# Adaptive-norm attention and expert layer on one core: loads and pads reordered at the start, five banks for the first maxima, sums inverted on 128 partitions, weights split in quarters

## Chip, cores and metric

The kernel runs on one core of a Trainium2 chip. The metric is the device time of one execution in microseconds.

## The reference

Input x is 4 batches of 1024 rows of 128 channels, in float32. Cut to its frame (h is a normalized x with a shift and scale per batch, drawn from a small conditioning vector; ga and gb are gates per batch):

```python
h = _layernorm(x) * (1 + ca) + sa
x = x + ga * attn(h)          # 16 heads of 8: softmax(q k^T) times v, v scaled per head; then Wproj
h = _layernorm(x) * (1 + cb) + sb
x = x + gb * ffn(h)           # W_in, top 2 of 8 experts (128 -> 512 -> 128, relu), W_out
```

The factor on v comes from a small network on the means of q and k (four terms of 16 inputs).

## The kernel before

**Units and cycles.** Attention is cut into 32 units: a group of four heads of one batch against one half (512) of the queries. A unit takes eight cycles, one for each 128 keys.

**Scores twice.** Per unit, the scores are computed once with queries on the partitions, only to take each query's maximum (the "max" fills, VectorE's reduction at L813), and once with keys on the partitions, for the exponential that ScalarE writes into the tile `probs` (L693, from `quad` at L703). The maxima run LEAD = 12 cycles ahead: cycle -12 starts unit 0's, cycle -4 unit 1's. When a unit's 32 reductions are done they are folded (L821), split on GpSimd into a high and a low part (L1083 to L1086), transposed on TensorE ("mturn", L672), copied to `mrows` by ScalarE and stored by SP into two spare rows of Q (`max_rows`, L337), so that the second score product already has the maximum subtracted. Q and K carry each value as a rounded part and a rest, in 24 of 32 rows a head; the other rows ("pads") are zeros and ones, which SP writes to the DRAM copies of q and k from 16 partitions of `probs` (`store_pads`, L317: 512, 128 and 384 KB a batch). For that reason ScalarE waits for `pads_stored0` and `pads_stored` at cycle 0 before its first exponential.

**PSUM.** Banks 0 to 2 take the A pieces (maxima and a few others, drained by VectorE), 3 to 5 the B pieces (exponentials, transposes, up projections, drained by ScalarE), 6 the down projections, 7 the product of probabilities and V (`pv`).

**Order.** Every engine runs one program written out by hand over the same cycles, counted from c = -12; `order(c)` and `EXTRA` say which piece stands where, and semaphores count what is filled and drained. So a wait holds everything behind it on its engine. SP issues all DMAs; ahead of the cycles it loads x, stores q and k of batch 0 with their pads, loads group 0, then 33 small weights, then the pads of batches 1 to 3. Group w's Q and K are loaded by `load_group(w)` into one of four buffers.

**Per half** (8 of 512 rows each), once its four units are done, the second stage runs between the other cycles: SP loads the softmax sums into `den` and the unnormalized outputs into `oc` (r = 1), VectorE inverts `den` (L907, r = 3), TensorE spreads the inverses over 8 rows a head by a product with the selector `sel` ("p_den", L589, r = 4), VectorE multiplies `oc` by it (L884), then projection (L596, r = 5), normalization, transposes, W_in, logits (L612), routing. The experts' up and down projections (L467 to L469) follow, one up and one down of 512 columns each cycle.

**Expert weights.** GpSimd splits each expert's two matrices (128 x 1024 together) into a rounded part and a rest (`split_expert`, L1117 and L1118) in cycles 3 to 38, and SP stores both to DRAM, behind a wait for the split.

Of the kernel before, what the change touches and what calls it, by code (L numbers as in the profile page):

```python
# [6 lines left out]
F32 = mybir.dt.float32  # L7
# [15 lines left out]
HT = HALF // P  # L23
CH = DM // P
STRIP = 32
PARTS = 3 * HD
VW = HD + 1
EPS = 1e-5
# [83 lines left out]
for c in range(-LEAD, LAST):  # L112
    for piece in order(c):
# [9 lines left out]
        elif piece[0] not in ("pv", "down"):  # L123
            B_AT[piece] = len(B_AT)
A_SLOTS, B_SLOTS = 3, 3
MAX_HEADS = ((0, 1), (2, 3))
EXP_HEADS = ((2, 3), (0, 1))

# [23 lines left out]
def build(nc, a, out):  # L152
    with ExitStack() as ctx:
        def sb(name, shape, dt=F32):
            return ctx.enter_context(nc.sbuf_tensor(name, shape, dt))
# [34 lines left out]
        bpsi2_bc = sb("bpsi2_bc", [MB, HD]); mix_bc = sb("mix_bc", [MB, T])  # L190
        temp_bc = sb("temp_bc", [MB, 1]); gamma_col = sb("gamma_col", [MB, 1])

        ident = sb("ident", [P, P]); rev = sb("rev", [P, E]); root = sb("root", [P, B * NT]); sel = sb("sel", [H, H, HD])
        siluT = sb("siluT", [P, B])
        mod_col = sb("mod_col", [P, 4, B])
        gate_bc = sb("gate_bc", [P, 2, B * C])
# [30 lines left out]
        w_hi = sb("w_hi", [P, 2, DM + CH * C], F32R); w_lo = sb("w_lo", [P, 2, DM + CH * C], F32R)  # L227
        route_bc = sb("route_bc", [P, 2, HALF])

        oc = sb("oc", [P, HALF]); den = sb("den", [H, HALF])  # L230
        xg = sb("xg", [P, HT, C]); x1 = sb("x1", [P, 2, HT, C])
        xn = sb("xn", [P, HT, C]); h2T = sb("h2T", [P, HALF])
        gt0 = x1[:, :, :, :].rearrange("p i t c -> p (i t c)")
# [17 lines left out]
        def bank(i):  # L251
            return ps[:, i, :]

        def a_bank(key):
            return bank(A_AT[key] % A_SLOTS)

        def b_bank(key):
            return bank(A_SLOTS + B_AT[key] % B_SLOTS)
# [44 lines left out]
        def _(sp):  # L303
# [8 lines left out]
            def store_pads(b):  # L312

                heads = slice(H * b, H * (b + 1))
                for dst, src in ((q_dram[heads, PARTS:STRIP, :], zeros), (k_dram[heads, PARTS:PARTS + 2, :], ones),
                                 (k_dram[heads, PARTS + 2:STRIP, :], zeros)):
                    sp.dma_start(dst, src.unsqueeze(1).broadcast_to([H, dst.shape[1], N])).then_inc(sig("pads_stored" if b else "pads_stored0"), 16)  # L317
# [53 lines left out]
            for r in range(2):  # L371
                sp.wait_ge(sig("hi_ready"), 2 * r + 2)
                sp.wait_ge(sig("lo_ready"), 2 * r + 2)
                store_qk(0, r)
            load_group(0)
            sp.wait_ge(sig("blocks_zero"), 3)
            for dst, src in loads:
                sp.dma_start(dst, src).then_inc(sig("loaded"), 16)  # L378
            for b in range(1, B):
                store_pads(b)  # L380

            for c in range(-LEAD, LAST):
                if (c + LEAD + 8) % PER == 0:
                    w = (c + LEAD + 8) // PER
                    if w < UNITS:
                        load_group(w)
                for b in range(1, B):
                    for r in range(2):
                        if c == qk_cycle(b, 2 * r + 1) + 2:
                            sp.wait_ge(sig("qk_split"), 4 * (b - 1) + 2 * r + 2)  # L390
                            store_qk(b, r)
                if c == KA["kmean"] + 1:
                    sp.wait_ge(sig("b_drained"), B_AT["kmean",] + 1)
                    sp.dma_start(mean_dram[:, :, :].rearrange("r b c -> b r c"), qkm[:, :].rearrange("b (r c) -> b r c", r=2)).then_inc(sig("means_stored"), 16)
                    sp.wait_ge(sig("means_stored"), 16)
                    for r in range(2):
                        sp.dma_start(qk[:, r * HD:(r + 1) * HD], mean_dram[r].rearrange("b (h d) -> (b h) d", d=HD)).then_inc(sig("qk_means"), 16)
                if c == KA["kout"] + 3:
                    sp.wait_ge(sig("fac_ready"), 1)
                    sp.dma_start(fac_dram[:, :], fac[:, :]).then_inc(sig("fac_stored"), 16)  # L400
                    sp.wait_ge(sig("fac_stored"), 16)
                    for b in range(B):
                        sp.dma_start(vfac[:, b:b + 1], fac_dram[b * H:(b + 1) * H, :].rearrange("h (d o) -> (h d) o", o=1)).then_inc(sig("fac_loaded"), 16)
                if c % PER == PER - 2 and 0 <= (c + 2) // PER < UNITS:
                    max_rows((c + 2) // PER)
                for e in range(E):
                    if c == split_cycle(e):
                        if e >= 2:
                            sp.wait_ge(sig("w_split"), e - 1)
                        sp.dma_start(w_raw[:, e % 2, 0:DM], a["L0_ffn_W1"][e]).then_inc(sig(f"raw_loaded{e % 2}"), 16)  # L410
                        sp.dma_start(w_raw[:, e % 2, DM:].rearrange("p (c d) -> p c d", d=C), a["L0_ffn_W2"][e].rearrange("(c p) d -> p c d", p=P)).then_inc(sig(f"raw_loaded{e % 2}"), 16)
                    if c == split_cycle(e) + 4:
                        sp.wait_ge(sig("w_split"), e + 1)
                        for i, src in enumerate((w_hi, w_lo)):
                            sp.dma_start(w_dram[e, i], src[:, e % 2, :].bitcast(F32)).then_inc(sig(f"w_stored{e % 2}"), 16)
                if c >= PER and c % PER == 0 and c // PER - 1 < UNITS:
                    w = c // PER - 1
                    sp.wait_ge(sig("o_moved"), w + 1)
                    sp.dma_start(o_dram[w].rearrange("j r n -> (j r) n"), oT[:, w % 2, :]).then_inc(sig(f"o_stored{w % 2}"), 16)
                for h in range(HALVES):  # L420
                    r = c - half_start(h)
                    if r == -12:
                        if h:
                            sp.wait_ge(sig("a_drained"), A_AT["p_proj", h - 1] + 1)
                        sp.dma_start(xg[:, :, :], a["L0_attn_x"][h // 2][HALF * (h % 2):HALF * (h % 2 + 1)].rearrange("(t p) c -> p t c", p=P)).then_inc(sig("xg_loaded"), 16)
                    if r == R["load"]:
                        for p in range(2):
                            sp.wait_ge(sig(f"o_stored{p}"), 16 * NG // 2 * (h + 1))
                        if h:
                            sp.wait_ge(sig("a_filled"), A_AT["p_proj", h - 1] + 1)  # L430
                        o_h = o_dram[NG * h:NG * (h + 1)].rearrange("w j r n -> (w j) r n")
                        sp.dma_start(den[:, :], o_h[:, HD, :]).then_inc(sig("sums_loaded"), 16)
                        sp.dma_start(oc[:, :], o_h[:, 0:HD, :]).then_inc(sig("o_loaded"), 16)
                    if r == R["rturn"] + 1:
                        sp.wait_ge(sig("b_drained"), B_AT["p_rturn", h] + 1)
                        if h >= 2:
                            for p in range(2):
                                sp.wait_ge(sig(f"route_loaded{p}"), 16 * E // 2 * (h - 1))
                        sp.dma_start(route_dram[h % 2], routeT[:, :]).then_inc(sig("route_stored"), 16)
                    if c == FIRST_UP + DOWN_AFTER + (h + 1) * E * CH + 2:  # L440
                        sp.wait_ge(sig("y_ready"), h + 1)
                        sp.dma_start(out[h // 2][HALF * (h % 2):HALF * (h % 2 + 1)].rearrange("(t p) c -> p t c", p=P), y[:, h % 2, :, :]).then_inc(sig(f"stored{h % 2}"), 16)
                n = c - FIRST_UP
                if n % CH == 2 and 0 <= n // CH < BLOCKS:
                    load_route(n // CH)
                if (n + 4) % CH == 0 and 0 <= (n + 4) // CH < BLOCKS:
                    load_w((n + 4) // CH, 0)
                if (n + 2) % CH == 0 and 0 <= (n + 2) // CH < BLOCKS:
                    load_w((n + 2) // CH, 1)
# [6 lines left out]
        def _(pe):  # L456
            mm = nc.tensor.matmul

            def fill_a(key):
                need(pe, "a_drained", A_AT[key] - A_SLOTS + 1)  # L460

            def fill_b(key):
                need(pe, "b_drained", B_AT[key] - B_SLOTS + 1)
# [120 lines left out]
            def second_stage(piece):  # L584
                name, h = piece
                if name == "p_den":
                    pe.wait_ge(sig("sums_inverted"), h + 1)
                    fill_a(piece)
                    mm(a_bank(piece), sel[:, :, :].rearrange("k h d -> k (h d)"), den[:, :], start=True, stop=True).then_inc(sig("a_filled"), 1)  # L589
                if name == "p_proj":  # L590
                    pe.wait_ge(sig("a_drained"), A_AT["p_den", h] + 1)
                    if h == 0:
# [477 lines left out]
        def _(pool):  # L1070
# [42 lines left out]
            def split_expert(e):  # L1113
                pool.wait_ge(sig(f"raw_loaded{e % 2}"), 32 * (e // 2 + 1))
                if e >= 2:
                    pool.wait_ge(sig(f"w_stored{e % 2}"), 32 * (e // 2))
                ch.link(copy(w_hi[:, e % 2, :], w_raw[:, e % 2, :]))  # L1117
                tt(w_lo[:, e % 2, :], w_raw[:, e % 2, :], w_hi[:, e % 2, :].bitcast(F32), ALU.subtract).then_inc(sig("w_split"), 1)  # L1118

            def second_stage(h, r):  # L1120
                b, i = h // 2, h % 2
# [28 lines left out]
            for b in range(B):  # L1150
                nc.gpsimd.memset(V[:, b, :], 1.0).then_inc(sig("v_ones"), 1)
            pool.wait_ge(sig("ident"), 2)
            copy(sel[:, :, :], ident[0:H, 0:H].unsqueeze(2).broadcast_to([H, H, HD])).then_inc(sig("sel_set"), 1)
            for b in range(1, B):
                s = slice(b * NT, (b + 1) * NT)
                pool.wait_ge(sig("var1"), NT * (b + 1))
# [53 lines left out]
```

## Time and profile before

| | us |
|---|---|
| median of 2 runs | 1232.39 (1231.37 to 1233.41) |
| profiled execution, its time | 1235.03 |
| profiled execution, its span | 1233.2 |
| TensorE busy | 1060.4 (86%) |
| VectorE busy | 892.3 (72%) |
| ScalarE busy | 784.1 (64%) |
| GpSimd busy | 638.3 (52%) |

PE is TensorE's matmuls, PEld its weight loads, DVE VectorE, ACT ScalarE, POOL GpSimd, SPq the queue of SyncE that issues DMAs. Busy shares are means over stages with different limits; a number in brackets behind an instruction is the idle time of its engine just ahead of it, with the one that ended it. The granted clock (PEclk) is a share of TensorE's full 2.4 GHz.

### The profile page before, as it was taken

Reading aid. Unit: us, or ns where it says so; the run is one execution under the profiler, and the core shown is the slowest. Engines: PE = TensorE matmul, PEld = TensorE weight load, DVE = VectorE, ACT = ScalarE, POOL = GpSimd, SP = SyncE. Lnnn points to the kernel's source line nnn. Section 1 sums busy time; section 2 is a strip of 40 time slices with the busy share of each in tenths; the row PEclk is TensorE's granted clock in tenths of the full one; section 3 lists DMA queues with packets and bytes.
Section 4 is the critical chain, followed back from the end, with each engine's and each line's share of the span. In section 5 each row is a group of like instructions: output and inputs, shape, how many; then the busy total and the mean of one; then the engine's idle time right before and its main releaser. Section 6 shows DMA issues by size and latency. Waiting matters only on the chain.

```text
span 1233.2 us, 18736 instructions
## 1 busy us (share of the span) xinstructions
PE 1060.4 (86%) x6136; PEld 496.1 (40%) x6136; DVE 892.3 (72%) x1605; ACT 784.1 (64%) x1438; POOL 638.3 (52%) x762
## 2 busy tenths in 40 slices
PE   4317777779999999989998999899999999998797
PEld 3102222223444444434444444444444444445565
DVE  5727768886777777777777778777777778704787
ACT  2006667677767776777766776677677767774332
POOL 2701426423657565566656565656465656563212
PEclk9557879998999999999989999999899989998799
DMA  8571646633333344324423443343333333233363
GB/s 199 99 119 55 229 137 220 227 111 105 131 121 121 130 130 130 96 96 145 150 81 108 145 126 118 110 138 121 117 116 121 130 122 95 94 113 105 121 186 120
DMA packets 91577, 158.38 MB, mean 128 GB/s; under 512 B 11493, under 2 KB 29721, under 8 KB 91481
## 3 DMA queue, kind: packets, MB, share of 16 engines
q1 hardware_dynamic: 91480, 157.18, 41.7%
q8 instruction: 51, 0.84, 0.3%
q14 instruction: 46, 0.37, 0.1%
HBM read 120.83 MB, written 35.79 MB: 127 GB/s over the span
## 4 chain that ended last, share of the span: by engine, by line
PE 64%; DVE 18%; ACT 6%; issue 5%; SPq 4%; DMA 1%; POOL 1%; DVEq 0%; POOLq 0%; ACTq 0%
PE ps L488 15%; PE ps L503 14%; PE ps L467 11%; PE ps L469 8%; PE ps L468 8%; DVE mxp L813 8%; ACT probs L693 5%; DVE weighted L965 3%; DVE mid_lo L974 2%; SPq L317 2%; PE ps L493 1%; SPq L378 1%; DVE mid_hi L973 1%; PE ps L589 1%; PE ps L628 1%
## 5 line engine op out<-in xcount | busy, mean ns | idle before, releaser
L813 DVE TENSOR_REDUCE mxp<-ps 128x1 f32<-128x512 f32 x1024 | 656.9, 683 | 199.8 <-PE ps L488 187.7
L693 ACT ACTIVATE probs<-ps 128x512 f32<-128x512 f32 x1024 | 556.5, 596 | 237.4 <-PE ps L493 236.4
L488 PE MATMUL ps<-K,Q 32*128 32x512 f32 x1024 | 274.2, 528 | 125.1 <-DVE mxp L813 65.4
L488 PEld LDWEIGHTS ps<-K,Q 32*128 32x128 f32 x1024 | 103.0, 192 | 449.8 <-DVE mxp L813 366.7
L503 PE MATMUL ps<-probs,V 128*32 128x512 f32 x2048 | 282.6, 625 | 0.0
L1095 POOL CAST mid_hi<-mid 128x512 fp32r<-128x512 f32 x209 | 128.1, 613 | 286.5 <-ACT mid L693 286.4
L1096 POOL TENSOR_TENSOR mid_lo<-mid,mid_hi 128x512 fp32r<-128x512 f32 x209 | 266.9, 1277 | 16.7
L493 PE MATMUL ps<-Q,K 32*128 32x512 f32 x1024 | 266.9, 514 | 0.0
L693 ACT ACTIVATE mid<-ps,b1T 128x512 f32<-128x512 f32 x256 | 177.3, 692 | 93.4 <-PE ps L469 70.7
L467 PE MATMUL ps<-t_hi,w_hi 128*128 128x512 f32 x256 | 127.7, 499 | 11.3 <-ACT probs L693 10.5
L1104 POOL TENSOR_TENSOR accT<-accT,weighted 128x512 f32<-128x512 f32 x64 | 83.6, 1306 | 83.6 <-DVE weighted L965 83.6
L467 PE MATMUL ps<-mid_hi,w_hi 128*128 128x512 f32 x256 | 104.8, 409 | 6.4 <-issue 5.8
L493 PEld LDWEIGHTS ps<-Q,K 32*128 32x128 f32 x1024 | 99.3, 187 | 14.5 <-ACT probs L693 13.4
L469 PE MATMUL ps<-t_lo,w_hi 128*128 128x512 f32 x256 | 104.4, 408 | 0.0
L965 DVE TENSOR_TENSOR weighted<-ps,route_bc 128x512 f32<-128x512 f32 x64 | 44.2, 691 | 82.9 <-PE ps L469 82.9
L469 PE MATMUL ps<-mid_lo,w_hi 128*128 128x512 f32 x256 | 104.0, 406 | 0.0
L468 PE MATMUL ps<-t_hi,w_lo 128*128 128x512 f32 x256 | 103.9, 406 | 0.0
L468 PE MATMUL ps<-mid_hi,w_lo 128*128 128x512 f32 x256 | 103.4, 404 | 0.0
L467 PEld LDWEIGHTS ps<-t_hi,w_hi 128*128 128x128 f32 x256 | 49.1, 192 | 74.5 <-ACT probs L693 56.8
L503 PEld LDWEIGHTS ps<-probs,V 128*32 128x32 f32 x2048 | 41.0, 110 | 65.8 <-ACT mid L693 45.9
L467 PEld LDWEIGHTS ps<-mid_hi,w_hi 128*128 128x128 f32 x256 | 49.5, 193 | 23.2 <-issue 10.2
L468 PEld LDWEIGHTS ps<-mid_hi,w_lo 128*128 128x128 f32 x256 | 50.1, 196 | 11.8
(182 smaller groups left out, 814.7 us busy)
## 6 DMA issues: line engine op xcount, KB each, us to landing
w_hi<-w_dram SPq DMA_DIRECT2D x128, 256.0 KB, 2.9
w_lo<-w_dram SPq DMA_DIRECT2D x128, 256.0 KB, 3.7
K<-k_dram SPq DMA_DIRECT2D x32, 512.0 KB, 5.6
route_bc<-route_dram SPq DMA_DIRECT2D x64, 256.0 KB, 4.1
Q<-q_dram SPq DMA_DIRECT2D x32, 256.0 KB, 4.4
o_dram<-oT SPq DMA_DIRECT2D x32, 256.0 KB, 2.0
q_dram<-qk_hi SPq DMA_DIRECT2D x8, 512.0 KB, 4.6
k_dram<-qk_hi SPq DMA_DIRECT2D x8, 512.0 KB, 5.6
```

The lines of the kernel that those rows point to most:

```text
L467: mm(to, w, x, start=start, stop=False)
L468: mm(to, w_other, x, start=False, stop=False)
L469: return mm(to, w, x_other, start=False, stop=stop)
L488: mm(a_bank(("max", c, k, i)), Q[wm % BUFS][s, P * nt:P * (nt + 1)], K[wm % BUFS][s, HALF * mh:HALF * (mh + 1)], start=True, stop=True).th ...
L493: mm(b_bank(("exp", c, k, i)), K[w % BUFS][s, P * mt:P * (mt + 1)], Q[w % BUFS][s, :], start=True, stop=True).then_inc(sig("b_filled"), 1)
L503: m = mm(ps[STRIP * j:STRIP * (j + 1), O_BANK, :], V[:, w // (2 * NG), at:at + STRIP], probs[:, c % 2, j, :], start=(mt == 0), stop=(mt == ...
L693: return act_fn(dst, b_bank(key)[part, cols] if src is None else src(b_bank(key)), func, **kw).then_inc(sig("b_drained"), 1)
L813: red(mxp[:, wm % 2, i // 2, i % 2, 2 * k + j:2 * k + j + 1], a_bank(("max", c, k, j)), X, ALU.max).then_inc(sig("a_drained"), 1)
L965: tt(weighted[:, n % 2, :], bank(D_BANK), route_bc[:, n % 2, :], ALU.mult).then_inc(sig("weighed"), 1)
L1095: ch.link(copy(mid_hi[:, s, :], mid[:, f % 2, :]))
L1096: tt(mid_lo[:, s, :], mid[:, f % 2, :], mid_hi[:, s, :].bitcast(F32), ALU.subtract).then_inc(sig("mid_split"), 1)
L1104: tt(accT[:, h % 2, :], accT[:, h % 2, :], weighted[:, n % 2, :], ALU.add).then_inc(sig("moe_added"), 1)
```

## The change

- SP loads groups 0, 1 and 2 at once, ahead of the small weights; the pads of batches 1 to 3 are issued at cycle -1, behind the store of unit 0's maxima rows (cycle -2), instead of ahead of the cycles.
- The 48 maxima fills ahead of cycle 0 rotate over five banks (0, 1, 2, 6, 7); the first A fill behind them waits until all 48 are drained.
- `den` holds the sums on 128 partitions (16 heads x 8 pieces of 64 columns) instead of 16 partitions of 512. The selector becomes eight matrices of 128 x 128, built by eight copies on GpSimd, and the product becomes eight matmuls of 64 columns.
- Each expert's split runs in four quarters of 256 columns, a copy and a subtraction for each.

```diff
-            load_group(0)
+            for w in range(3):
+                load_group(w)
             sp.wait_ge(sig("blocks_zero"), 3)
             for dst, src in loads:
                 sp.dma_start(dst, src).then_inc(sig("loaded"), 16)
-            for b in range(1, B):
-                store_pads(b)
...
-                    if w < UNITS:
+                    if 3 <= w < UNITS:
                         load_group(w)
...
+                if c == -1:
+                    for b in range(1, B):
+                        store_pads(b)
...
+FIRST_FILLS, FIRST_BANKS = sum(k[0] == "max" and k[1] < 0 for k in A_AT), (0, 1, 2, 6, 7)
...
-            return bank(A_AT[key] % A_SLOTS)
+            return bank(FIRST_BANKS[A_AT[key] % len(FIRST_BANKS)] if A_AT[key] < FIRST_FILLS else A_AT[key] % A_SLOTS)
...
-                need(pe, "a_drained", A_AT[key] - A_SLOTS + 1)
+                i = A_AT[key]
+                if i < FIRST_FILLS:
+                    need(pe, "a_drained", i - len(FIRST_BANKS) + 1)
+                else:
+                    pe.wait_ge(sig("a_drained"), max(FIRST_FILLS, i - A_SLOTS + 1))
...
-                        sp.dma_start(den[:, :], o_h[:, HD, :]).then_inc(sig("sums_loaded"), 16)
+                        sp.dma_start(den[:, :], o_h[:, HD, :].rearrange("h (a n) -> h a n", a=PIECES)).then_inc(sig("sums_loaded"), 16)
...
-                    mm(a_bank(piece), sel[:, :, :].rearrange("k h d -> k (h d)"), den[:, :], start=True, stop=True).then_inc(sig("a_filled"), 1)
+                    n = HALF // PIECES
+                    for i in range(PIECES):
+                        m = mm(a_bank(piece)[:, n * i:n * (i + 1)], sel[:, i, :, :].rearrange("k h d -> k (h d)"), den[:, :], start=True, stop=True)
+                    m.then_inc(sig("a_filled"), 1)
...
-                ch.link(copy(w_hi[:, e % 2, :], w_raw[:, e % 2, :]))
-                tt(w_lo[:, e % 2, :], w_raw[:, e % 2, :], w_hi[:, e % 2, :].bitcast(F32), ALU.subtract).then_inc(sig("w_split"), 1)
+                n = (DM + CH * C) // 4
+                for i in range(4):
+                    part = slice(n * i, n * (i + 1))
+                    ch.link(copy(w_hi[:, e % 2, part], w_raw[:, e % 2, part]))
+                    m = tt(w_lo[:, e % 2, part], w_raw[:, e % 2, part], w_hi[:, e % 2, part].bitcast(F32), ALU.subtract)
+                m.then_inc(sig("w_split"), 1)
...
-            copy(sel[:, :, :], ident[0:H, 0:H].unsqueeze(2).broadcast_to([H, H, HD])).then_inc(sig("sel_set"), 1)
+            for i in range(PIECES):
+                copy(sel[:, i, :, :], ident[:, i:P:PIECES].unsqueeze(2).broadcast_to([P, H, HD])).then_inc(sig("sel_set"), 1)
```

## Rows read from the trace of the kernel before

**Rows 1.** The page, part 4: the chain that ended last, by engine.
```profile
PE 64%; DVE 18%; ACT 6%; issue 5%; SPq 4%; DMA 1%; POOL 1%; DVEq 0%; POOLq 0%; ACTq 0%
```

**Rows 2.** Order of instructions at the start: start us, us, engine, line, operation [idle before].
```profile
39.09 1.29 DVE L813 TENSOR_REDUCE mxp<-ps 128x1 f32<-128x512 f32 x2 [4.47 <-PE ps L488]
50.51 0.42 SPq L317 DMA_DIRECT2D q_dram<-probs  x1
85.30 0.79 PE L488 MATMUL ps<-K,Q 32*128 32x512 f32 x2 [22.65 <-DMA K<-k_dram]
90.74 1.12 PE L531 MATMUL ps<-ident,x_all 128*128 128x128 f32 x4
93.00 1.21 SPq L337 DMA_DIRECT2D Q<-mrows  x2
99.68 1.28 ACT L693 ACT_TABLE_LOAD   x1
100.97 1.08 ACT L693 ACTIVATE probs<-ps 128x512 f32<-128x512 f32 x2
```

**Rows 3.** The reciprocal's group, then TensorE around three of the eight, in time.
```profile
L907 DVE RECIPROCAL den<-den x8: 3329/3330/3332, 237.0 to 1127.9; 16x512 f32<-16x512 f32 x8
240.97 0.79 PE L488 MATMUL ps<-K,Q 32*128 32x512 f32 x1 [2.84 <-DVE mxp L813]
490.21 0.79 PE L488 MATMUL ps<-K,Q 32*128 32x512 f32 x1 [2.14 <-DVE mxp L813]
750.65 1.09 PE L589 MATMUL ps<-den,sel 16*128 16x512 f32 x2 [0.17 <-DVE mxp L813]
1131.25 1.69 PE L589 MATMUL ps<-den,sel 16*128 16x512 f32 x2 [4.14 <-DVE den L907]
```

**Rows 4.** A slice behind one reciprocal: busy of PE, PEld, DVE, ACT, POOL; PEclk, DMA, GB/s.
```profile
490.80:492.30 1.50, 1.50 (x6) 0.50 (x2) 1.30 (x3) 1.08 (x2) 0.85 (x4) 0.50 0.00 0
```

**Rows 5.** GpSimd, VectorE and TensorE around expert 2's split, in order of time.
```profile
150.78 2.34 POOL L1118 TENSOR_TENSOR w_lo<-w_raw,w_hi 128x1024 fp32r<-128x1024 f32 x1
150.81 2.39 DVE L853 TENSOR_TENSOR psq<-psi 64x64 f32<-64x64 f32 x1
153.86 0.79 PE L488 MATMUL ps<-K,Q 32*128 32x512 f32 x1 [2.82 <-DVE mxp L813]
```

**Rows 6.** Slices while the pads leave, columns as in rows 4.
```profile
70.00:80.00 10.00, 0.00 (x0) 0.00 (x0) 0.00 (x0) 0.00 (x0) 0.00 (x0) 0.50 0.98 103
82.00:83.00 1.00, 0.00 (x0) 0.00 (x0) 0.00 (x0) 0.00 (x0) 0.00 (x0) 0.50 0.74 254
```

**Rows 7.** First up-projection matmul of successive cycles (two ordinary, two behind the reciprocal).
```profile
481.50 0.50 PE L467 MATMUL ps<-t_hi,w_hi 128*128 128x512 f32 x1
484.97 0.50 PE L467 MATMUL ps<-t_hi,w_hi 128*128 128x512 f32 x1
492.87 0.80 PE L467 MATMUL ps<-t_hi,w_hi 128*128 128x512 f32 x1
498.96 0.48 PE L467 MATMUL ps<-t_hi,w_hi 128*128 128x512 f32 x1
```

**Rows 8.** Eight short passes: 8 columns each (the chain in time), 128 columns (order of instructions).
```profile
266.00 1.03 PE ps L612 x8
368.41 1.06 PE L596 MATMUL ps<-wproj_g,oc 128*128 128x128 f32 x8
```

**Rows 9.** The load of the sums: its line, and its time to landing.
```profile
L432 SPq DMA_DIRECT2D den<-o_dram x8: 317/318/342, 233.7 to 1123.6; - x8
...
DMA to landing us min/median/max: 1.7/1.8/2.5
```

**Rows 10.** GpSimd's groups: ns min/median/max at 1024 columns, the page's mean at 512.
```profile
L1117 POOL CAST w_hi<-w_raw x8: 1032/1036/1037, 98.1 to 244.9; 128x1024 fp32r<-128x1024 f32 x8
L1118 POOL TENSOR_TENSOR w_lo<-w_raw,w_hi x8: 2339/2366/2762, 99.2 to 246.1; 128x1024 fp32r<-128x1024 f32 x8
L1096 POOL TENSOR_TENSOR mid_lo<-mid,mid_hi 128x512 fp32r<-128x512 f32 x209 | 266.9, 1277 | 16.7
```

More of the change, by code:

```diff
@@ L25 @@
 STRIP = 32
+PIECES = 8
 PARTS = 3 * HD
@@ L191, in build @@
         temp_bc = sb("temp_bc", [MB, 1]); gamma_col = sb("gamma_col", [MB, 1])
-        ident = sb("ident", [P, P]); rev = sb("rev", [P, E]); root = sb("root", [P, B * NT]); sel = sb("sel", [H, H, HD])
+        ident = sb("ident", [P, P]); rev = sb("rev", [P, E]); root = sb("root", [P, B * NT]); sel = sb("sel", [P, PIECES, H, HD])
         siluT = sb("siluT", [P, B])
@@ L228, in build @@
         route_bc = sb("route_bc", [P, 2, HALF])
-        oc = sb("oc", [P, HALF]); den = sb("den", [H, HALF])
+        oc = sb("oc", [P, HALF]); den = sb("den", [P, HALF // PIECES])
         xg = sb("xg", [P, HT, C]); x1 = sb("x1", [P, 2, HT, C])
```

## The prediction

> **What bounds the kernel now.** I read the chain that ended last first. TensorE holds 64% of it and VectorE 18%, and most of the rest is work that feeds them [rows 1]: over most of the span TensorE is full, so what can be won is where it stands still. Then I read the order of instructions for such places. There are three kinds, and each has a part of the change aimed at it.
>
> First, the start. VectorE takes the first maximum at 39.09 and works off the 32 of group 0; then TensorE stands 22.65 us for K of group 1, which is queued behind the small weights and behind nine writes of zeros and ones (the pads) that begin at 50.51 [rows 2]. The first exponential runs at 100.97 [rows 2].
>
> Second, once in each of the eight halves VectorE inverts the sums in one reciprocal on 16 partitions, 3.33 us [rows 3]. No maximum is taken meanwhile, the three banks fill, and TensorE stands 2.84 us in the first half and 2.14 in the one at 486 (the four others up to the seventh like it, 2.07 to 2.14); in the last half it waits 4.14 us for the inverse itself [rows 3]. After the stop the granted clock is 0.50 for some microseconds, the lower of the two levels, 1.2 GHz [rows 4].
>
> Third, while GpSimd splits expert 2's weights, a square of 64x64 elements on VectorE takes 2.39 us and ends just after GpSimd's 2.34 us subtraction; TensorE stands 2.82 us [rows 5].
>
> **The change part by part.** The sum is made against the profiled execution, 1235.03 us (span 1233.2). The median of the runs is 1232.39, 2.6 lower; I take the saving off the median.
>
> *Loads ahead, five banks, pads later.* With groups 1 and 2 loaded at once the 22.65 us wait goes. With five banks TensorE (0.79 a pair) stays ahead and VectorE takes a pair each 1.29 us [rows 2]. The 34th reduction, after which group 0's maxima are folded, is then done at 39.09 + 34 x 0.645 = 61.0. One more reduction and the fold, about 0.9, free the banks for the next pair, whose 0.79 us puts the transposes of that cycle at 62.7. From those to the store of the maxima rows took 2.26 us (90.74 to 93.00) [rows 2], so SP issues it at 65.0, 28 us earlier than now. But the pads, which stood ahead of it in SP's queue, now stand behind it: after its 1.21 us of issue they begin at 66.2, 15.7 later than before. ScalarE may not write its first exponential before all pads have left the probability tile, a wait which the change keeps. They took from 50.51 to the slice at 82 to 83 us in which the rate leaves its level (103 GB/s, then 254) [rows 2, 6], put at 82.3: 31.8 us. They would end at 98.0, with about 0.6 for the last completion 98.6. The table load of 1.28 us [rows 2] probably stands behind that wait, so the first exponential runs at about 99.9 instead of 100.97. Of 22.65 us some 1 is left; if the table load goes ahead of the wait 2.4. I take 1.3. The bounds are -2 (maxima held up behind the larger loads, or a later rise of the clock, which is 0.50 here both ways [rows 6]) and +4. Behind the pads SP holds only expert 0's raw weights and group 3, needed more than ten microseconds later, as they are now. The small weights land after some 3 us more of queue; the first use is four cycles into the exponentials. The eight copies for the selector run on GpSimd in an idle stretch before it has batch 1's moments: nothing. The wait for all 48 early maxima at the change of banks falls into the wait for the pads: nothing there, and about one 0.8 us refill if that cover goes.
>
> *Sums on 128 partitions.* The reciprocal has 64 elements a partition instead of 512: 3.33 / 8 = 0.42, about 0.47 with a fixed part. VectorE's four reductions take 4 x 0.645 = 2.6 of a cycle of 3.47 [rows 7], so that is covered; without the cover it would be 0.47 in each half. What the stop costs is read from the same rows, the distance of the first up-projection matmul of successive cycles: 3.47 us ordinarily (481.50 to 484.97), but 7.90 and 6.09 in the two cycles after the reciprocal [rows 7]. The other five halves of this kind, read the same way, give 12.8 to 14.1 for the two, the mean of the six is 13.6. At full clock those two would hold 6.94 of ordinary work, 1.09 for today's sums matmul [rows 3] and about 1.06 for the projection [rows 8] with 0.1 for a small transpose: 9.2. So a stop with the fall of the clock costs 4.4 to 4.5. Against it stands the new sums matmul: eight products of 128x128 by 64 columns, two passes each, 16 weight loads instead of two. No row has 64 columns, but eight such passes take 1.03 us with 8 columns and 1.06 with 128 [rows 8]; 64 lies between, 0.13 a pass, 2.1 us for 16, 1.0 more than today. TensorE is full there, so it counts whole. Six halves: 6 x (4.45 - 1.0) = 20.7. The first half, where VectorE is nearly as full as TensorE, I put at 2.84 + 1.2 for the clock - 1.0 = 3.0. In the last, 4.14 becomes 1.3 (-2.9), the clock some 2.1, less 1.0: 4.0. Together 27.7. Bounds: if the 16 passes cost no more than today's two 36; if only the stop goes and the clock falls as before, about 10: the stops are 2.84 + 6 x 2.13 + 2.9 = 18.5, and at the lower clock today's 1.09 is about 2.0, so the new matmul costs some 2 more in half of them and 1 in the rest.
> The load of the sums becomes 128 pieces of 256 B where it was 16 of 2 KB. It lands in 1.8 us, and the shortest time from issue to use is 3.3 (233.7 to 237.0) [rows 9]: covered, until it takes almost twice as long.
>
> *Weights in quarters.* GpSimd's subtraction is 1.28 us at 512 columns and 2.37 at 1024 [rows 10], so 0.19 fixed; a quarter is 0.73, the copy by the same fixed part 0.40, and with links the expert takes about 5.1 us instead of 3.5. That is beside GpSimd's idle time except around 182 to 189 us, where the maxima of group 3 stand behind it and SP behind that: up to 2 lost. For it, the square at 150.81 should wait 0.7 at most: 1.7 us of TensorE's 2.82, and if the fall of the clock after it stays away as well, about 2.5 more; two smaller ones of this kind give some 1.5. I take 4, bounds -2 and +7.
> The Trainium skill, SBUF — State Buffer, section "SBUF: two separate sides", says that VectorE with two SBUF inputs and GpSimd share a port pair that one of them holds for its whole instruction. The square ending with GpSimd's instruction agrees [rows 5]; by the rule the wait shrinks with the piece and the 4 us stand; by the row alone the square might be slow for itself, and the sum would be 29 instead of 33.
>
> Sum: 1.3 + 27.7 + 4 = 33.0. 1232.4 - 33.0 = 1199.4; on the profiled execution 1202.0.
>
> **The rivals.** *The pads are hidden.* If they landed by the time the exponentials could start (65.0 + 1.2 + a landing, some 72 us), the start would give 29 instead of 1.3: 1172. For it: TensorE's 22.65 us wait is the longest in the trace. Against: the same bytes would have to leave in 6 us, and they ran at about 103 GB/s with nothing beside them [rows 6].
> The page SBUF — State Buffer of the Trainium skill, section "Door 1: The DMA port swizzle", gives 104 GB/s for data in partitions 0 to 15, and the pads' source is 16 partitions; the trace agrees, 103. By it the pads take 30 us wherever they are put.
>
> *The clock still falls.* The halves keep their stretch at 0.50 [rows 4], since other short waits around the sums stay. Then the sums give 10, and the time is 1232.4 - 15.3 = 1217. For it: in the first 200 us the clock also falls after waits that the change doesn't touch. Against: cycles without a reciprocal run at 3.47 with no fall [rows 7].
>
> *Slower: a pass has a price whatever its columns.* If each of the 16 passes took as long as one of today's two, 0.53, the sums matmul would be 8.5 us, 6.4 over my 2.1 in each of eight halves: 51 more, 1251. The forecast is used up from 5.2 us for that matmul, 0.33 a pass. Against: 0.13 for 8 and for 128 columns [rows 8].
>
> *The quarters do nothing*, the square being slow for itself: 1203, inside the forecast's range.
>
> **How the numbers follow.** Forecast, 1190 to 1210: 0.70. Clock still falls, 1210 to 1222: 0.18. Pads hidden: 0.07. Slower: 0.03; the rest is scattered. The range, 1188 to 1218, takes the bounds of the start and of the quarters and two thirds of the second rival; it leaves out the hidden pads, the slower case and the edge of the second. About 2%, 24.6 us, is what a measurement of this kernel can tell from no change: faster by more needs less than 1207.7. Nearly nine tenths of the forecast and all of the hidden pads lie there, and little else: 0.72; within 2% 0.26; slower 0.02.
>
> **What would show it.** The profile after should show group 1's maxima directly behind group 0's, no wait for K; the pads issued from about 66 us; a TensorE nearly idle from about 71 to 98 us, and the first exponential at 98 to 101. A first exponential near 72 would prove the first rival. The reciprocals should last about 0.5 us, with no 0.50 clock behind them; the two cycles should come to some 10.2 us (13.6 before); 16 passes in about 2.1 us. The square at expert 2 should be under 1 us. I am wrong if the start gives more than 5 us or costs time, if the clock still falls in the halves, or if 16 passes take over 3 us.

## The result, and the profile after

The changed kernel takes 1201.53 us (1199.49 and 1203.58) against 1232.39: ratio 0.9745, 95% interval 0.9698 to 0.9793, faster. Its profiled execution took 1203.58 us, span 1201.7; the one before 1235.03 and 1233.2, so 31.5 us have to be found in the two traces. Run again with the experiments, the same kernel took 1195.84 (four runs, 1193.26 to 1199.44): ratio 0.9711, 0.9674 to 0.9748.

The chain by engine hardly moved; compare with [rows 1]. What changed are the places where TensorE stands.

```profile
PE 63%; DVE 19%; ACT 6%; DMA 4%; issue 4%; SPq 3%; POOL 2%; DVEq 0%; POOLq 0%; ACTq 0%
```

*The start.* The order of instructions of the changed kernel answers to [rows 2].

```profile
40.28 20.42 DVE L825 TENSOR_REDUCE mxp<-ps 128x1 f32<-128x512 f32 x34 [6.23 <-PE ps L497]
64.42 1.20 SPq L340 DMA_DIRECT2D Q<-mrows  x2
65.66 0.45 SPq L320 DMA_DIRECT2D q_dram<-probs  x1
98.25 1.28 ACT L705 ACT_TABLE_LOAD   x1 [29.28 <-DMA k_dram<-probs]
99.54 1.08 ACT L705 ACTIVATE probs<-ps 128x512 f32<-128x512 f32 x2
100.28 0.76 PE L497 MATMUL ps<-K,Q 32*128 32x512 f32 x1 [30.28 <-ACT probs L705]
```

The 22.65 us wait for K is gone: 34 reductions follow each other without a gap and the maxima are stored at 64.42 instead of 93.00. But the wait came back under another name. ScalarE stands 29.28 us for the pads, TensorE 30.28 us for ScalarE, and the first exponential runs at 99.54 instead of 100.97: 1.43 us. The slice from 70 to 80 us (columns as in rows 4) shows the pads at the rate of [rows 6].

```profile
70.00:80.00 10.00, 0.01 (x2) 0.00 (x0) 1.29 (x2) 0.00 (x0) 0.00 (x0) 0.50 0.95 100
```

*Expert 2's split*, for [rows 5], in order of time:

```profile
148.65 0.73 POOL L1133 TENSOR_TENSOR w_lo<-w_raw,w_hi 128x256 fp32r<-128x256 f32 x1
148.75 0.71 DVE L865 TENSOR_TENSOR psq<-psi 64x64 f32<-64x64 f32 x1
150.11 0.49 PE L497 MATMUL ps<-K,Q 32*128 32x512 f32 x1 [0.57 <-DVE mxp L825]
153.41 0.76 PE L497 MATMUL ps<-K,Q 32*128 32x512 f32 x1 [0.56 <-ACT mrows L705]
170.83 0.65 PE L497 MATMUL ps<-K,Q 32*128 32x512 f32 x1 [2.60 <-ACT probs L705]
197.09 0.47 PE L497 MATMUL ps<-K,Q 32*128 32x512 f32 x1 [1.60 <-DMA Q<-mrows]
```

The square takes 0.71 us instead of 2.39, ending with GpSimd's quarter beside it, and TensorE's 2.82 us wait is 0.57. Yet the matmul at 153.41 takes 0.76 us where the one at 150.11 took 0.49: the granted clock fell all the same, with no longer wait ahead of it. It fell once more behind the wait of 2.60 us at 170.83, whose counterpart the kernel before passed at the higher clock. Matched with theirs in the kernel before, TensorE's matmuls of the maxima are 4.0 us ahead at 157.61 (1.4 of them from the start) and only 2.0 at 178.64. Two lines of the kernel before:

```profile
173.85 0.47 PE L488 MATMUL ps<-K,Q 32*128 32x512 f32 x1 [2.55 <-ACT probs L693]
195.63 0.50 PE L488 MATMUL ps<-K,Q 32*128 32x512 f32 x1 [1.90 <-DVE mxp L813]
```

*A half.* First the reciprocal's group (ns min/median/max) and the last half's sums matmul, for [rows 3]; then the cycles behind one reciprocal with the sums matmul between them, for [rows 7]; then a slice, for [rows 4].

```profile
L919 DVE RECIPROCAL den<-den x8: 541/544/553, 234.2 to 1102.6; 128x64 f32<-128x64 f32 x8
1103.16 2.00 PE L600 MATMUL ps<-den,sel 128*128 128x64 f32 x16 [1.35 <-DVE den L919]
```

```profile
477.07 0.50 PE L476 MATMUL ps<-t_hi,w_hi 128*128 128x512 f32 x1
480.65 1.97 PE L600 MATMUL ps<-den,sel 128*128 128x64 f32 x16
482.43 0.48 PE L476 MATMUL ps<-t_hi,w_hi 128*128 128x512 f32 x1
486.88 0.47 PE L476 MATMUL ps<-t_hi,w_hi 128*128 128x512 f32 x1
```

```profile
482.40:483.90 1.50, 1.50 (x8) 1.06 (x7) 0.75 (x1) 0.43 (x1) 0.00 (x0) 1.00 0.06 16
```

The two cycles last 5.36 + 4.45 = 9.81 us, where they lasted 13.99. The 16 passes have no idle time ahead of them, and the clock behind them is 1.00. In the six halves of this kind the two cycles sum to 58.9 us instead of 81.6.

Read at the eight reciprocals, before minus after, the saving grows like this: 2.9 us at the first, then 5.0, 7.9, 12.1, 16.3, 16.8, 21.4 and 25.3, and 31.5 at the end. So the 31.5 are 1.4 for the start, 1.4 for the stretch from there to the first reciprocal (the quarters), 2.2 for the first half, 20.3 for the six halves and 6.2 for the last with the tail. The weak step from 16.3 to 16.8 is two cycles of 5.98 and 5.96 us at 770 to 782, where the kernel before has one such cycle; it takes 2.5 of the 22.75 that the six halves won. TensorE's waits for VectorE there are the same in both kernels (1.46 and 0.62 us), but the granted clock is 0.51 from 776 to 782, where the kernel before had 1.00. The second execution of the changed kernel has this fall at the same place; why it comes, no run shows.

### The profile page after: what moved, and what is told of

Its sections match the earlier page's. It is cut to its first block, busy times and chain, and to the rows that moved or that the text cites. A ratio compares the mean times of both kernels' runs of the same rounds, so it can differ in the third digit from the quotient of the medians.

```text
span 1201.7 us, 19015 instructions
## 1 busy us (share of the span) xinstructions
PE 1046.4 (87%) x6248; PEld 499.2 (42%) x6248; DVE 867.1 (72%) x1605; ACT 784.8 (65%) x1438; POOL 650.3 (54%) x817
## 4 chain that ended last, share of the span: by engine, by line
PE 63%; DVE 19%; ACT 6%; DMA 4%; issue 4%; SPq 3%; POOL 2%; DVEq 0%; POOLq 0%; ACTq 0%
PE ps L497 15%; PE ps L512 13%; PE ps L476 11%; DVE mxp L825 9%; PE ps L478 8%; PE ps L477 8%; ACT probs L705 4%; DVE weighted L977 3%; DVE mid_lo L986 3%; SPq L320 2%; PE ps L502 1%; DVE mid_hi L985 1%; PE ps L600 1%; DMA k_dram<-probs 1%; PE ps L640 1%
## 5 line engine op out<-in xcount | busy, mean ns | idle before, releaser
L497 PE MATMUL ps<-K,Q 32*128 32x512 f32 x1024 | 270.4, 523 | 108.6 <-ACT probs L705 41.7
L476 PEld LDWEIGHTS ps<-mid_hi,w_hi 128*128 128x128 f32 x256 | 48.6, 190 | 23.2 <-issue 10.5
L477 PEld LDWEIGHTS ps<-mid_hi,w_lo 128*128 128x128 f32 x256 | 49.2, 192 | 11.6
```

The source lines that it names most:

```text
L476: mm(to, w, x, start=start, stop=False)
L477: mm(to, w_other, x, start=False, stop=False)
L497: mm(a_bank(("max", c, k, i)), Q[wm % BUFS][s, P * nt:P * (nt + 1)], K[wm % BUFS][s, HALF * mh:HALF * (mh + 1)], start=True, stop=True).th ...
```

## The experiments

The experiments ran in three sessions on three chips (the three parts and the three banks; the next four; the last four), each with the kernel before beside it. A ratio is against that one, so across sessions ratios compare better than medians. In the edits, "..." marks what is left out.

**The three parts, each alone.** The start:

```
+FIRST_FILLS, FIRST_BANKS = sum(k[0] == "max" and k[1] < 0 for k in A_AT), (0, 1, 2, 6, 7)
...
-            load_group(0)
+            for w in range(3):
+                load_group(w)
...
-            for b in range(1, B):
-                store_pads(b)
...
+                if c == -1:
+                    for b in range(1, B):
+                        store_pads(b)
...
```

> The kernel before with the start alone: groups 0 to 2 ahead of the small weights, five banks for the first maxima, the pads behind the first maxima's store. My theory, the pads set the first exponential: 34 reductions back to back from about 40, the pads issued at about 66, TensorE nearly idle to about 100, first exponential at 99 to 100 instead of 100.97, and the time 1 to 2 us shorter, 1230.7. Rival, the banks and loads are worth most of the 22.65 us wait: first exponential near 72 to 80 and 1205 to 1212. The halves keep their 3.3 us reciprocals in both.

Measured: 1230.25 (10 runs), ratio 0.9971, 0.9949 to 0.9993; that is 1 to 6 us. The first exponential in its order of instructions:

```profile
99.05 1.09 ACT L700 ACTIVATE probs<-ps 128x512 f32<-128x512 f32 x2
```

1.9 us earlier than before: the pads hold it, and the rival at 1205 to 1212 falls.

The sums:

```
-                        sp.dma_start(den[:, :], o_h[:, HD, :]).then_inc(sig("sums_loaded"), 16)
+                        sp.dma_start(den[:, :], o_h[:, HD, :].rearrange("h (a n) -> h a n", a=PIECES)).then_inc(sig("sums_loaded"), 16)
...
+                    for i in range(PIECES):
+                        m = mm(a_bank(piece)[:, n * i:n * (i + 1)], sel[:, i, :, :].rearrange("k h d -> k (h d)"), den[:, :], start=True, stop=True)
```

> The kernel before with the sums on 128 partitions alone. My theory, nearly the whole gain lies here and is two things in each half, the stop and the stretch at granted clock 0.50 behind it: the two cycles after a reciprocal go from about 13.6 to 9.8 us, no 0.50 clock at 240 to 248, and the time is 27 to 30 us shorter, 1202 to 1205. Rival, only the stop goes and the clock still falls: about 10 us, 1222. Second rival, the parts help only together (a free bank or an earlier GpSimd is needed too): 15 to 20 us.

Measured: 1200.93 (4 runs), ratio 0.9744, 0.9696 to 0.9791: 26 to 37 us, as much as the whole change. The two cycles last 9.8 us in each of the six halves and the clock stays. No other part is needed for that, so the second rival falls too. In its first 240 us only the selector and the shape of the sums' tile differ from before, and yet the first reciprocal comes 5.5 us later (242.55), since the granted clock stayed low longer. One execution does not tell why. A slice of it, whose clock was 0.81 before:

```profile
100.00:120.00 20.00, 15.81 (x77) 5.55 (x77) 11.23 (x20) 13.43 (x28) 2.17 (x1) 0.50 0.03 14
```

The quarters:

```
-                ch.link(copy(w_hi[:, e % 2, :], w_raw[:, e % 2, :]))
-                tt(w_lo[:, e % 2, :], w_raw[:, e % 2, :], w_hi[:, e % 2, :].bitcast(F32), ALU.subtract).then_inc(sig("w_split"), 1)
...
+                for i in range(4):
+                    part = slice(n * i, n * (i + 1))
+                    ch.link(copy(w_hi[:, e % 2, part], w_raw[:, e % 2, part]))
+                    m = tt(w_lo[:, e % 2, part], w_raw[:, e % 2, part], w_hi[:, e % 2, part].bitcast(F32), ALU.subtract)
...
```

> The kernel before with the weights split in quarters alone. My theory after the trace of the changed kernel: the square at expert 2 goes from 2.39 to about 0.7 us and TensorE's 2.82 us wait to about 0.6, but the granted clock still falls somewhere near 150 to 200, so 1 to 3 us in all, 1229 to 1231. Rival as first put, the fall of the clock goes too: 4 us or more, 1228. Other rival, the longer split makes GpSimd late for the maxima of the groups: nothing or a loss of 2.

Measured: 1226.99 (10 runs), ratio 0.9938, 0.9908 to 0.9969: 4 to 11 us, above what I expected from the first profile. The square, and the slice behind it, whose clock was 0.60 before:

```profile
149.04 0.70 DVE L853 TENSOR_TENSOR psq<-psi 64x64 f32<-64x64 f32 x1
```

```profile
150.00:160.00 10.00, 7.91 (x59) 2.99 (x59) 8.62 (x19) 7.55 (x16) 4.47 (x8) 1.00 0.59 207
```

Here the fall stays away, and the first reciprocal comes 4.9 us earlier than before. In this profile the fall is not gone for good: it comes at 166 instead, behind a wait of 2.60 us for ScalarE. By the ratios the three parts alone add up to 43 us (3.6, 31.6 and 7.6), with intervals that together allow 35 to 50; the changed kernel's 31.4 and 35.6, each within some 5 or 6, lie below and at the lower edge of that, and whether the parts share some of their gain stays open.

**Five banks against three**, in the changed kernel:

```
-FIRST_FILLS, FIRST_BANKS = sum(k[0] == "max" and k[1] < 0 for k in A_AT), (0, 1, 2, 6, 7)
+FIRST_FILLS, FIRST_BANKS = sum(k[0] == "max" and k[1] < 0 for k in A_AT), (0, 1, 2)
```

> The changed kernel with three banks for the first maxima instead of five. Theory, the pads gate the start: the first reductions get gaps where the three banks are full or empty, but what is lost there moves the pads, which are issued behind the first maxima's store: each microsecond by which the maxima are later is one microsecond of the first exponential. So three banks cost what the gaps add over 34 reductions: 0 if TensorE's 0.79 us a pair keeps ahead, up to 34 x 0.3 = 10 if each pair waits for its bank. I expect 2 to 6 us more than the changed kernel. Rival, the time between is hidden in a wait for the pads: within 1 us of it.

Measured: 1208.97 (1204.59 to 1213.38), ratio 0.9818, 0.9756 to 0.9881; the changed kernel has 0.9711 to 0.9745. VectorE now waits before every pair, the store of the maxima is issued 7.9 us later, and the first exponential runs as much later:

```profile
41.77 1.29 DVE L825 TENSOR_REDUCE mxp<-ps 128x1 f32<-128x512 f32 x2 [0.29 <-PE ps L497]
72.30 1.20 SPq L340 DMA_DIRECT2D Q<-mrows  x2
107.40 1.09 ACT L705 ACTIVATE probs<-ps 128x512 f32<-128x512 f32 x2
```

So the two added banks are worth about 8 us at the start, though the start as a whole wins only 1.4 in the profile: without them the moved pads would have cost 6. By the ratios three banks cost 9 to 13, more than the 2 to 6 that I expected. The profiled execution hides this, being only 1.2 us longer than the first profile of the changed kernel; at the first reciprocal (235.69 against 234.18) it is only 1.5 us late, as its clock was the higher one on the way.

**The same kernel again.**

> The changed kernel once more, on the chip and in the rounds of the three others, to have its spread and a base for them. Expected: 1199 to 1205, the stretches at granted clock 0.50 up to about 260 us at other places than in its first profile, while the halves from 350 on repeat within a microsecond.

Measured: 1195.84, 0.9711, lower than expected. Its profiled execution is 6.9 us shorter than the first one, and all of it lies ahead of the first reciprocal (226.69 instead of 234.18), nearly all of it between 137 and 167 in the time of the first. The same instructions have nearly the same waits, but the clock differs; first the first profile, then this one.

```profile
150.00:160.00 10.00, 8.52 (x41) 3.33 (x41) 6.40 (x15) 5.09 (x10) 3.64 (x6) 0.52 0.46 156
```

```profile
150.00:160.00 10.00, 8.29 (x56) 2.52 (x56) 8.06 (x16) 8.48 (x17) 3.58 (x4) 1.00 0.54 186
```

At each later reciprocal the distance between the two is 7.1 to 7.3 us, so everything from there on repeats.

**The pads out of the way.** Batches 1 to 3 copy theirs from batch 0's in DRAM, and ScalarE no longer waits for them:

```
+                if b:
+                    for dram in (q_dram, k_dram):
+                        sp.dma_start(dram[heads, PARTS:STRIP, :], dram[0:H, PARTS:STRIP, :]).then_inc(sig("pads_stored"), 16)
+                    return
...
-                        act.wait_ge(sig("pads_stored"), 16 * 3 * (B - 1))
```

> The changed kernel with the pads of batches 1 to 3 copied from those of batch 0 in DRAM, two transfers a batch, at the same place in SP's queue; the exponentials no longer wait for them. My theory, the 30.28 us in which TensorE stands still are the pads' reading of the probability tile and nothing else: first exponential at 70 to 72 instead of 99.54. What SP's queue holds behind the pads (raw weights, group 3, the second store of maxima) is then late by as long as the transfers block it: with the rate of before, 103 GB/s, to about 90 to 95, which gives back 5 to 15 of the 28; at twice the rate nothing. So 15 to 28 us less than the changed kernel. Rival, something else is due at 100 as well (values, weights, the rise of the clock): under 5 us.

Measured: 1169.22 (1164.38 to 1174.39), ratio 0.9494, 0.9447 to 0.9540; 26.6 us less than the changed kernel in the same rounds. Order of instructions, then a slice, then the transfers (KB each, median us to landing):

```profile
64.80 0.55 SPq L320 DMA_DIRECT2D q_dram<-q_dram  x1
...
67.92 0.59 SPq L320 DMA_DIRECT2D k_dram<-k_dram  x1
...
70.54 1.09 ACT L709 ACTIVATE probs<-ps 128x512 f32<-128x512 f32 x2
71.28 0.76 PE L501 MATMUL ps<-K,Q 32*128 32x512 f32 x1 [2.14 <-ACT probs L709]
```

```profile
68.00:70.00 2.00, 0.80 (x4) 0.29 (x4) 1.12 (x3) 0.85 (x3) 0.00 (x0) 0.50 1.13 426
```

```profile
q_dram<-q_dram SPq DMA_DIRECT2D x3, 512.0 KB, 6.9
k_dram<-k_dram SPq DMA_DIRECT2D x3, 512.0 KB, 7.6
```

The first exponential is 29 us earlier. The last of the six copies lands 12 us after the first is issued (64.80 to 76.81), where the nine from the tile took 32.6 (65.66 to 98.25), and SP is free of them after 3.7 us of issue. This is the start that my first rival described; it needed another source for the pads, one that the exponentials do not overwrite.

The same copies, spread over the kernel:

```
-                if c == -1:
-                    for b in range(1, B):
-                        store_pads(b)
+                for b in range(1, B):
+                    for i in range(2):
+                        if c == 2 * NG * PER * (b - 1) + 24 + 4 * i:
+                            store_pads(b, i)
```

> The same copies in DRAM, but each batch's two transfers issued in the cycles 24 and 28 of the batch ahead, far behind the start. Theory: first exponential at 70 to 72 and nothing behind it in SP's queue late, so 25 to 29 us less than the changed kernel, about 1174, if the stretches of granted clock 0.50 up to 260 us stay as long as they are. Rival, the work that now runs beside the first 100 us (raw weights, batch 1's turns) becomes the bound: 10 to 15 us less.

Measured: 1172.21 (1162.27 to 1173.01), ratio 0.9494, 0.9436 to 0.9552: the same as with the copies at the start, within intervals of some 6 or 7 us either way. Once the exponentials do not wait for the pads, a better place for them shows no gain.

**How long a stop brings the clock down.** The inverse five times:

```
+                    for _ in range(4):
+                        ch.link(nc.vector.reciprocal(den[:, :], den[:, :]))
                     nc.vector.reciprocal(den[:, :], den[:, :]).then_inc(sig("sums_inverted"), 1)
```

> The changed kernel with the inverse of the sums taken five times in a row (the result is the same), so that VectorE stops for about 3.0 us again, near the 3.33 of before, while the layout on 128 partitions, its load and the 16 passes stay. Theory, the stop with the fall of the clock behind it is the gain: the two cycles behind it go from 9.8 back to 13 to 14.5 us, a stretch at 0.50 follows, and the kernel takes 24 to 32 us more, about 1229. Rival, the gain lies in something else of the new layout (shorter waits for the load, an earlier projection): under 10 us more.

Measured: 1224.68 (7 runs), ratio 0.9941, 0.9914 to 0.9967; 28.8 us more than the changed kernel in the same rounds. TensorE in time, then a slice:

```profile
479.60 0.49 PE L497 MATMUL ps<-K,Q 32*128 32x512 f32 x1 [1.70 <-DVE mxp L825]
...
480.28 3.64 PE L600 MATMUL ps<-den,sel 128*128 128x64 f32 x16 [0.18 <-DVE mxp L825]
483.68 0.77 PE L476 MATMUL ps<-t_hi,w_hi 128*128 128x512 f32 x1
...
489.64 0.48 PE L476 MATMUL ps<-t_hi,w_hi 128*128 128x512 f32 x1
```

```profile
480.80:483.80 3.00, 3.00 (x16) 3.00 (x15) 0.62 (x2) 0.44 (x1) 0.43 (x3) 0.50 0.02 5
```

VectorE stops for 2.9 us, TensorE for 1.70; the same 16 passes take 3.64 us at the lower clock. The two cycles come to 11.7, 14.9, 11.7, 14.8, 11.6 and 13.2: in three of the six the clock fell, in three only the stop is there. So the stop and the fall are two terms, about 1.9 and another 1.5 to 3.1. TensorE's stop is 1.65 to 1.70 us in all six, so what decides whether the clock falls stays open. With the long inverse the whole change, start and quarters included, would have won some 8.

Three times:

> The changed kernel (1195.8 on the second chip, 1201.5 on the first) with the inverse taken three times, VectorE stopped for about 1.7 us where five times made it 2.9 and once 0.54. With five TensorE stood 1.70 us, so the filled banks cover about 1.2 us. Theory: with 1.7 us TensorE stands about 0.5 us and the granted clock stays: the two cycles behind it go from 9.8 to 10.3, 3 to 5 us more in all. Rival, any stop brings the fall of the clock: the two cycles at 13 or more and 20 to 28 us more, as with five.

Measured: 1208.03 (1204.46 to 1213.17), ratio 0.9814, 0.9773 to 0.9855. VectorE stops for 1.7 us:

```profile
481.75 0.49 PE L497 MATMUL ps<-K,Q 32*128 32x512 f32 x1 [0.51 <-DVE mxp L825]
...
482.44 1.97 PE L600 MATMUL ps<-den,sel 128*128 128x64 f32 x16 [0.18 <-DVE mxp L825]
```

TensorE stands 0.51 us, the passes take 1.97 and all six halves give 10.5: the stop alone, no fall. That decides against the rival. In the two other halves of the same run TensorE stands longer, 1.47 us in the first and 2.52 in the last, and behind both the clock does fall to 0.50 (238 to 246 and 1107 to 1113). The total is above my 3 to 5, which left these two out: the last half, where TensorE waits for the inverse itself, went from 7.0 to 10.9, which makes 8 with the six. By the ratios it is 8 to 13 over the changed kernel; what is beyond 8 lies inside the intervals.

**On top of the copied pads.** Three banks again, with that edit of the banks:

> The kernel with the pads copied in DRAM (1169.2) with three banks for the first maxima instead of five. Theory: with three banks each pair of maxima waits 0.28 us for its matmuls, 25 pairs, so the first maxima are stored about 8 us later (as 72.30 against 64.42 in the two earlier runs) and nothing else hides it: first exponential at 78 to 79 instead of 70.54, 6 to 8 us more, 1176. Rival, the later start is given back by the granted clock, as in the first profile with three banks, which was only 1 us longer: under 2 us more.

Measured: 1176.19 (1174.19 to 1187.12), ratio 0.9570, 0.9520 to 0.9621. The first exponential is 10 us later:

```profile
80.60 1.08 ACT L709 ACTIVATE probs<-ps 128x512 f32<-128x512 f32 x2
```

The profiled execution took 1187.12 us, 11 more than the three others, so its 10 us, above the 8 of the theory, need not stand for them. The medians differ by 7.0, within the expected 6 to 8, the ratios by 9; the intervals of the two ratios still overlap a little. The weights whole again:

> The kernel with the pads copied in DRAM (1169.2) with the weights of the experts split whole again. Theory: squares and other VectorE work beside GpSimd's 2.3 us instructions take over 2 us again, TensorE waits 2 to 3 us for it up to three times in the first 200 us and the granted clock falls behind some of them: 3 to 9 us more, 1172 to 1178. Rival, the start is another one and nothing meets GpSimd's long instructions: within 2 us.

Measured: 1172.73, ratio 0.9522, 0.9493 to 0.9551; 3.5 us more by the medians, inside the intervals, so the times alone don't decide. The waits are back as they were before the change:

```profile
121.73 2.39 DVE L868 TENSOR_TENSOR psq<-psi 64x64 f32<-64x64 f32 x1
124.78 0.79 PE L501 MATMUL ps<-K,Q 32*128 32x512 f32 x1 [2.82 <-DVE mxp L828]
```

Four pieces instead of eight:

```
-PIECES = 8
+PIECES = 4
...
-... sel = sb("sel", [P, PIECES, H, HD])
+... sel = sb("sel", [H * PIECES, PIECES, H, HD])
...
-... den = sb("den", [P, HALF // PIECES])
+... den = sb("den", [H * PIECES, HALF // PIECES])
...
```

> The kernel with the pads copied in DRAM (1169.2) with the sums on 64 partitions by 128 elements instead of 128 by 64: eight passes of 128 columns instead of 16 of 64, one inverse of about 0.94 us (between 0.544 for 64 elements and 3.33 for 512) instead of 0.54. Theory: 0.94 is still below the 1.2 us that the filled banks cover, so TensorE doesn't stand, and the eight passes take 1.06 us (what eight passes of 128 columns take elsewhere) instead of 2.0: 0.9 in each of seven halves and 0.5 in the last, 6 to 7 us less, 1162 to 1163. Rival, the longer inverse brings a stop and the clock falls: 10 to 25 us more. Second rival, the columns set the time of the passes and nothing is won: within 1 us.

Measured: 1169.31 (1163.00 to 1169.75), ratio 0.9493, 0.9462 to 0.9524, the same as with eight. A pass in time, and the inverse's group with its mean:

```profile
446.40 1.13 PE L604 MATMUL ps<-den,sel 64*128 64x128 f32 x8
```

```profile
L922 DVE RECIPROCAL den<-den 64x128 f32<-64x128 f32 x8 | 7.5, 935 | 0.0
```

In the trace the six halves give 9.1 us for the two cycles instead of 9.8 and the last 6.7 instead of 7.0, 4.5 us in all. The medians do not show it, so this one stays unproved by times; the inverse of 0.94 us does stay under the cover, as I expected. The second rival falls by the trace: the same 1024 columns take 1.13 us in eight passes and 1.97 in sixteen.

## Why the prediction was right, and where a step missed

The forecast was 1199.4, a saving of 33.0; 1201.53 was measured, 30.9, and 31.5 in the profile. The terms did not all meet theirs, and that the sum came so near is partly luck: the last half gave 2.2 us more than its term and the quarters 2.6 less, the two cycles of the six halves 2.0 more, which a fall of the clock that the sum did not have took back, and another execution of the same kernel is 6.9 us shorter.

*The start*, 1.3: measured 1.43 in the profile and 1 to 6 us as a part alone. The steps held: store of the maxima predicted at 65.0 and found at 64.42, pads at 66.2 and 65.66, first exponential at 99.9 and 99.54. The table load does stand behind the wait for the pads. That the pads held the start is shown by copying them in DRAM, so that the exponentials need not wait for them: 26.6 us. By the Trainium skill, SBUF — State Buffer, section "Door 1: The DMA port swizzle", the rate of a transfer depends on how many ports its partitions reach, 104 GB/s for partitions 0 to 15. The runs agree: 100 GB/s from the tile's 16 partitions, and some 260 for the same bytes copied in DRAM (six of 512 KB in 12 us).

*The sums*, 27.7: 28.7 in the profile (2.2, 20.3 and 6.2), 26 to 37 as a part alone. The six halves gave 22.75 instead of 20.7, since the two cycles take 9.8 and not 10.2, and lost 2.5 of it at 770 to 782. The first half was put too high: 3.8 at 251 us, where 3.0 were forecast, but a wait of 2.19 us for a maximum (1.05 before) and a fall of the clock behind it leave 2.2. The last was put too low, 6.2 instead of 4.0; the three cycles behind its inverse alone sum to 8.5 instead of 13.7. The pieces came nearer: 16 passes 1.97 to 2.00 (2.1), inverse 0.544 (0.47), idle in the last half 1.35 (1.3), landing of the load 2.1 us instead of 1.8 and covered. That the stop and the fall are two terms is shown by the repeated inverse: 0.51 us of standing brings no fall in six halves, 1.70 in three of six. The rival "a pass has a price whatever its columns" falls by 0.12 us a pass where it put 0.53; up to 128 columns a pass does cost nearly the same, 0.12 at 64 and 0.14 at 128 in the run with four pieces. The bound "about 10" for a clock that falls as before is too high by its own terms: 18.5 less 2 in four halves and 1 in four is 6.5, which puts that rival at 1221, still inside its 1210 to 1222.

*The quarters*, 4: the term that was mis-sized. In the first profile they gave 1.4 us; as a part alone 7.6, between 4 and 11; and in the second profile of the changed kernel the same stage is another 6.7 us shorter, with nearly the same waits, so that the clock weighs more there than the split. The 1.7 us from the square's wait held (2.82 to 0.57 is 2.2). The step that failed is the fall of the clock behind it, which I added as 2.5 more: it came in one execution of the changed kernel and not in the other, behind nearly the same waits, and its price is larger than 2.5: between 150 and 167 the second execution gains some 5 us on the first. In the first profile the square's place gave 2.5 us in all, and the falls of the clock up to 179 took back 2.0 of them. My bounds of -2 and +7 were meant for the split and not for the clock, and the part alone reached past them. What was put at 1.5 for two smaller waits came to 1.1. The 1.26 us ahead of the matmul at 187.86 became 0.54, and the 1.90 us at 195.63 became 1.26 at 192.46 with no fall of the clock behind it, but then TensorE stood 1.60 us at 197.09 for the stored maxima, where it had not stood before. SP issued that store at 192.73, before at 191.69, although TensorE was some 3 us ahead: probably the price of the longer split that the prediction bounded at 2, which no run takes apart. The square shrank with the piece that GpSimd holds, 2.39 to 0.71, in each trace with quarters that is shown, and is 2.39 again with the weights whole. By the Trainium skill, SBUF — State Buffer, section "SBUF: two separate sides", one of the two engines holds the shared port pair for its whole instruction. The trace agrees: the square of 0.71 us runs beside a quarter of 0.73 and ends with it.

## What to carry to other kernels

A wait that is removed pays only up to the next one that is due: before counting 22 us, ask which transfer or engine stands at that same time, and here the answer was worth far more than the start itself (26.6 us for another source of the same bytes, against 1 to 6). A stop of VectorE costs TensorE what the filled banks do not cover, and past a point the clock on top: 0.5 us of standing cost only itself, 1.7 us up to three more in three places of six. Where the clock goes up and down with short waits, take several executions before you put a number on a stage.

## What was not expected of the hardware

Two executions of one program, with the same waits of TensorE up to little more than a tenth of a microsecond, had the granted clock at 0.52 and at 1.00 over the same ten microseconds; they differ by 6.7 us over that stage. A start that was 8 us later was only 1.2 us late at the end in one profile, though the medians differ by 7 to 13 (over sessions on different chips). The reciprocal on VectorE takes 0.544 us for 64 elements a partition, 0.935 for 128 and 3.33 for 512: by these three about 6.1 ns an element and 0.15 us fixed.
